# Depthwise convolution after a convolutional recurrence: four copies of y and 128x32 matmuls in place of one y and 64x64 matmuls

**Profile.** One profiled execution on the slowest core, in us unless ns is written; L12 is line 12 of the kernel. 1 busy time (PEld: TensorE's weight loads), 2 busy tenths in 40 slices (PEclk: granted clock), 3 DMA queues, 4 the chain that ended last, 5 costly groups with the idle time before them and its releaser, 6 DMA issues.

```text
span 90.4 us, 2470 instructions
## 1 busy us (share of the span) xinstructions
PE 82.8 (92%) x1024; PEld 70.8 (78%) x1024; DVE 45.6 (50%) x157; ACT 41.2 (46%) x143; POOL 29.1 (32%) x37
## 2 busy tenths in 40 slices
PE   4973999989999999999999999979969999999980
PEld 3652897778787887878888787768849999999970
DVE  4125147686566565665747566599981113122120
ACT  4064447567575775757667575720001113122120
POOL 5958779999999940000000000000000000000000
PEclk9999579999999999999999999999999999999999
DMA  1899999818999999999400000000000033033041
GB/s 29 245 278 228 282 232 330 216 45 134 111 106 121 128 123 103 115 123 127 47 0 0 0 0 0 0 0 7 0 0 0 7 116 116 7 123 123 6 171 62
DMA packets 6074, 8.73 MB, mean 97 GB/s; under 512 B 544, under 2 KB 4656, under 8 KB 5872
## 3 DMA queue, kind: packets, MB, share of 16 engines
q1 hardware_dynamic: 5728, 8.11, 50.1%
q0 software_dynamic: 192, 0.37, 1.7%
q10 hardware_dynamic: 144, 0.10, 0.3%
HBM read 6.66 MB, written 1.92 MB: 95 GB/s over the span
## 4 chain that ended last, share of the span: by engine, by line
PE 73%; DVE 13%; DMA 4%; ACT 4%; issue 2%; DVEq 0%; POOLq 0%
PE p_gates L389 13%; PE p_gates L385 10%; PE p_gates L392 10%; DVE y L352 8%; PE p_skip L404 7%; PE p_hT L398 7%; PE p_dw L467 6%; PE p_gates L467 6%; PE p_skip L467 6%; PE p_hT L467 5%; DMA bnv<-in_bn 4%; PE p_hT L399 4%; ACT L260 1%; DVE bias_of L370 1%; DVE h L338 1%
## 5 line engine op out<-in xcount | busy, mean ns | idle before, releaser
L251 POOL MEMSET toep<- 32x5376 f32 x4 | 18.3, 4572 | 0.2
L328 DVE TENSOR_TENSOR prod<-cell 128x96 f32<-128x96 f32 x32 | 8.5, 267 | 18.0 <-ACT cell L265 18.0
L389 PE MATMUL p_gates<-wg,hT 112*128 112x192 f32 x60 | 17.3, 371 | 0.0
L265 ACT ACTIVATE cell<-p_gates 128x192 f32<-128x192 f32 x32 | 10.5, 329 | 14.4 <-PE p_gates L392 14.4
L385 PE MATMUL p_gates<-wg,xa 128*128 128x192 f32 x64 | 16.7, 347 | 0.0
L392 PE MATMUL p_gates<-wg,xr 112*128 112x192 f32 x64 | 15.9, 333 | 0.6 <-DMA wg<-in_w_gates 0.6
L404 PE MATMUL p_skip<-hT,wk 112*128 112x128 f32 x64 | 12.8, 282 | 0.3 <-ACT hT L275 0.2
L392 PEld LDWEIGHTS p_gates<-wg,xr 112*128 112x128 f32 x64 | 11.3, 193 | 1.1 <-DMA xr<-in_x_r 1.1
L398 PE MATMUL p_hT<-ident,h 128*112 128x128 f32 x32 | 10.2, 320 | 2.0 <-DVE h L338 2.0
L344 DVE TENSOR_TENSOR y_rows<-p_skip,xa 128x128 f32<-128x128 f32 x32 | 11.9, 372 | 0.0
L389 PEld LDWEIGHTS p_gates<-wg,hT 112*128 112x128 f32 x60 | 9.5, 197 | 3.1 <-ACT hT L275 0.3
(11 more groups left out here) (57 smaller groups left out, 93.6 us busy)
## 6 DMA issues: line engine op xcount, KB each, us to landing
toep<-table SPq DMA_DIRECT2D x8, 336.0 KB, 15.1
out<-o_rows SPq DMA_DIRECT2D x5, 256.0 KB, 2.1
xa<-in_x_a SPq DMA_DIRECT2D x1, 1024.0 KB, 11.2
xa<-in_x_a SPq DMA_DIRECT2D x1, 512.0 KB, 6.7
xr<-in_x_r SPq DMA_DIRECT2D x1, 512.0 KB, 12.2
table<-parted SPq DMA_DIRECT2D x1, 336.0 KB, 5.5
xa<-in_x_a SPq DMA_DIRECT2D x2, 128.0 KB, 3.1
xa<-in_x_a SPq DMA_DIRECT2D x1, 256.0 KB, 5.0
```

Source lines behind the costliest of these rows:

```text
L251: pool.memset(toep[32 * q:32 * (q + 1), :, 1 - q % 2], 0.0).then_inc(toep_padded, 1)
L265: nc.scalar.activation(cell[s][:, FEAT:], p_gates[s][:, 0:GATES], ACT.Sigmoid).then_inc(acted[s], 1)
L328: nc.vector.tensor_tensor(prod[s][:, :], cell[s][:, 2 * FEAT:4 * FEAT], cell[s][:, 0:2 * FEAT], ALU.mult).then_inc(multiplied[s], 1)
L389: nc.tensor.matmul(p_gates[s][:, 0:GATES], hT[s][:, :], wg[0:KH, 1, :], start=False, stop=False)
```

**Old kernel.**

- time, median of 3 (lowest to highest): 92.58 us (92.09 to 92.65)
- profiled execution: its time / its span: 92.25 us / 90.4 us
- granted TensorE clock, mean share of full speed: 0.981
- TensorE matmuls busy: 82.8 us (92%)
- VectorE busy: 45.6 us (50%)
- ScalarE busy: 41.2 us (46%)
- GpSimd busy: 29.1 us (32%)
- DMA: 6,074 packets, 8.73 MB

**Task.**

```python
# x: (16, 96, 16, 16). First a masked 1x3 convolution to 192 gates and a recurrence down the 16 rows:
def step(carry, h_row):
    _h, c = carry
    s = conv1d(_h, w1, pad=1) + h_row            # 48 -> 192 channels, 3 taps along x
    o, f, i, g = split(sigmoid(s), 4)
    c = f * c + i * g
    _h = o * tanh(c)
    return (_h, c), _h
y = x + conv1x1(out_h, w_skip * mask_skip) + b_skip      # 48 -> 96 channels
# then seven depthwise convolutions of y, each with its batch norm, summed:
out = bn_eval(dwconv(y, w_lk (13x13), 1), ...)
for w, r in ((5x5, 1), (7x7, 1), (7x7, 2), (3x3, 3), (3x3, 4), (3x3, 5)):
    out = out + bn_eval(dwconv(y, w, r), ...)
```

**Change tried.** It lays y out anew: partitions of `y` are (quarter, row parity, x), its slots are pairs of rows, and quarter k holds the rows shifted by k pairs. During the recurrence each finished pair of rows is transposed in blocks of 32 into `turned`, and DMAs copy it into all four quarters of `y` on the queues of SyncE and GpSimd; the last pair is transposed straight into its home quarter and copied from there. The residual add writes (b, row parity, x). `toep` holds 64 words for each channel and partition, read from a larger table by eight DMAs on two queues, with no part left to zero; GpSimd zeroes the border slots of y instead. The depthwise part has 192 matmuls of 128 rows by 32 columns, two for each channel (moving 128 and 112 columns), accumulated in six banks; VectorE alone evicts. The filler matmuls go from 14 to 2. The matmuls of a third of the channels wait for that third's last pair.

```diff
-CPQ = C // QUADS
-SPARE = 32 - CPQ
-XH = W // 2
-PB = 2 * H
-ROW = XH * B
+HOMES = C // 32
+RP = H // 2
+REACH = 3
+CALLS = 2
+SLOTS = RP + REACH
+NG = C // QUADS
+PER_HOME = NG // HOMES
 K = 13
-HALVES = 2
-NG = CPQ // HALVES
-NB_OUT = NG * HALVES
-SETS = 4
-STORES = ((0, 2), (2, 4), (4, 6), (6, 8), (8, 10), (10, 11), (11, 12))
-REACH = K // 4
-SHIFTS = (0, -1, 1, -2, 2, -3, 3)
-PITCH = K + 1
-HALF = PITCH // 2
-TROWS = 2 * H
-TABLE = TROWS * PITCH
-WINDOW = H * PITCH
-ABOVE = H - 1 - K // 2
+TAPS = K + 4
+SPAN = 2 * W
+WORDS = 2 * CALLS
+PHASE = 2 * SPAN * WORDS
+TABLE = QUADS * PHASE
+RUN = W * WORDS
+ABOVE = W - 1 - K // 2
+BIAS_ROW = 6
+QUAD_ORDER = (0, 2, 1, 3), (2, 0, 3, 1)
+COPIED = ((0, 2), (2, 4), (4, 6), (6, 7))
+ORDER = ((0, 0), (0, 1), (1, 0), (0, 2), (1, 1), (1, 2))
+BANK = 4
+EVACUATED = ((0, 4), (4, 8), (8, 12), (12, 16), (16, 20), (20, 22), (22, 24))
...
-WARM_HOP = 14
+WARM_HOP = 2
...
-        y_rows = sb("y_rows", [128, STREAMS, XH, BS, 2, H])
-
-        y = sb("y", [128, 32, STREAMS, XH, BS])
+        y_rows = [sb(f"y_rows{s}", [C, BS, 2, W]) for s in range(STREAMS)]
+
+        turned = sb("turned", [C, RP - 1, 32, STREAMS, BS])
+
+        y = sb("y", [128, SLOTS, C, STREAMS, BS])
...
-        parted = sb("parted", [C, 2, TROWS, 2, HALF])
-
-        toep = sb("toep", [128, CPQ, 2, WINDOW])
-        o_rows = sb("o_rows", [128, NG, HALVES, ROW])
+        folded = sb("folded", [C, K, TAPS])
+
+        parted = sb("parted", [C, QUADS, 2, SPAN, 2, CALLS])
+
+        toep = sb("toep", [128, C, RUN])
+        o_rows = sb("o_rows", [128, NG, PIX])
...
-        p_out = (p_dw[0], p_hT[0]), (p_dw[1], p_gates[0]), (p_gates[1], p_hT[1]), (p_skip[0], p_skip[1])
+        p_out = p_dw[0], p_dw[1], p_gates[0], p_hT[0], p_gates[1], p_hT[1]
...
+        def load_toep(eng, rp):
+
+            eng.wait_ge(table_stored, 16 * (2 * HOMES - 1))
+            for quad in QUAD_ORDER[rp]:
+                p = 32 * quad + W * rp
+                eng.dma_start(toep[p:p + W], bass.AP(
+                    table.tensor, (QUADS - 1 - quad) * PHASE + rp * SPAN * WORDS,
+                    [[WORDS, W], [TABLE, C], [1, RUN]])).then_inc(toep_loaded[rp], 16)
+
+        def copy_rows(eng, lo, hi, quads):
+
+            for s in range(STREAMS):
+                eng.wait_ge(row_turned[s], hi)
+            for home in range(HOMES):
+                for quad in quads:
+                    k = (quad - home) % QUADS
+                    eng.dma_start(
+                        y[32 * quad:32 * (quad + 1), lo + k:hi + k, 32 * home:32 * (home + 1)].rearrange(
+                            "p r c s b -> p r (c s b)"),
+                        turned[32 * home:32 * (home + 1), lo:hi].rearrange("p r c s b -> p r (c s b)")).then_inc(
+                        y_copied[quads[0] // 2], 16)
+
+        def copy_last(eng, home):
+
+            eng.wait_ge(last_turned[home], STREAMS)
+            for k in range(1, QUADS):
+                quad = (home + k) % QUADS
+                eng.dma_start(
+                    y[32 * quad:32 * (quad + 1), RP - 1 + k, 32 * home:32 * (home + 1)].rearrange(
+                        "p c s b -> p (c s b)"),
+                    y[32 * home:32 * (home + 1), RP - 1, 32 * home:32 * (home + 1)].rearrange(
+                        "p c s b -> p (c s b)")).then_inc(last_copied[home], 16)
...
-            sp.wait_ge(folded_ready, 2)
-            sp.dma_start(table, parted[:, :, :, :, :].rearrange("c x r o e -> c (x r o e)")).then_inc(table_stored, 16)
-            sp.wait_ge(table_stored, 16)
-            for q in range(QUADS):
-                for xp in range(2):
-                    p = 32 * q + H * xp
-                    sp.dma_start(toep[p:p + H, :, q % 2], bass.AP(
-                        table.tensor, (2 * q * CPQ + xp) * TABLE,
-                        [[PITCH, H], [2 * TABLE, CPQ], [1, WINDOW]])).then_inc(toep_loaded, 16)
-
-            for lo, hi in STORES:
-                sp.wait_ge(act_evacuated, hi)
-                sp.wait_ge(dve_evacuated, hi)
+            sp.wait_ge(folded_ready, 4 * CALLS)
+            for home in range(HOMES):
+                rows = slice(32 * home, 32 * (home + 1))
+                for lo, hi, to in ((home, QUADS, 0), (0, home, QUADS - home)):
+                    if hi > lo:
+                        sp.dma_start(table[rows, to * PHASE:(to + hi - lo) * PHASE],
+                                     parted[rows, lo:hi].rearrange("c k r j o a -> c (k r j o a)")).then_inc(
+                            table_stored, 16)
+
+            load_toep(sp, 0)
+            sp.wait_ge(y_padded, 2)
+            for lo, hi in COPIED:
+                copy_rows(sp, lo, hi, (0, 1))
+            for home in (0, 2):
+                copy_last(sp, home)
+
+            for n, (lo, hi) in enumerate(EVACUATED):
+                sp.wait_ge(evacuated, n + 1)
                 sp.dma_start(out[:, lo:hi].rearrange("p g n -> p (g n)"),
-                             o_rows[:, lo:hi].rearrange("p g h n -> p (g h n)")).then_inc(stored, 16)
-            sp.wait_ge(stored, 16 * len(STORES))
+                             o_rows[:, lo:hi].rearrange("p g n -> p (g n)")).then_inc(stored, 16)
+            sp.wait_ge(stored, 16 * len(EVACUATED))
...
-            for xp in range(2):
-                nc.gpsimd.tensor_copy(
-                    parted[:, xp, ABOVE:ABOVE + K].rearrange("c r o e -> c r e o"),
-                    folded[:, :, xp:xp + PITCH].rearrange("c r (e o) -> c r e o", o=2)).then_inc(folded_ready, 1)
-
-
-            pool.wait_ge(folded_ready, 2)
-            for q in range(QUADS):
-                if q:
-                    pool.wait_ge(toep_padded, q)
-                pool.memset(toep[32 * q:32 * (q + 1), :, 1 - q % 2], 0.0).then_inc(toep_padded, 1)
+            for rpo in range(2):
+                for a in range(CALLS):
+                    for rp in range(2):
+                        at = 1 + rp - rpo + 2 * QUADS * a
+                        nc.gpsimd.tensor_copy(
+                            parted[:, :, rp, ABOVE:ABOVE + K, rpo, a],
+                            folded[:, :, at:at + 2 * QUADS - 1:2].rearrange("c x k -> c k x")).then_inc(
+                            folded_ready, 1)
+            for n, lo in enumerate((0, RP)):
+                pool.memset(y[:, lo:lo + REACH], 0.0).then_inc(y_padded, 1)
+            load_toep(pool, 1)
+            pool.wait_ge(y_padded, 2)
+            for lo, hi in COPIED:
+                copy_rows(pool, lo, hi, (2, 3))
...
-            act.wait_ge(bias_ready, 1)
-            for g in range(NG):
-                act.wait_ge(group_done, g + 1)
-                nc.scalar.activation(o_rows[:, g, 0], p_out[g % SETS][0][:, g // SETS * ROW:(g // SETS + 1) * ROW],
-                                     ACT.Identity, bias=bias_g[:, 2 * g:2 * g + 1]).then_inc(act_evacuated, 1)
+            nc.scalar.copy(bias_g[:, :], p_dw[1][:, 0:NG]).then_inc(bias_ready, 1)
+            copy_last(act, 1)
...
-                    y_rows[:, s, :, :, :, t].rearrange("c x b p -> c x p b"),
-                    p_skip[s][:, 0:PIX].rearrange("c (x p b) -> c x p b", p=2, b=BS),
-                    xa[:, t, s].rearrange("c (x p b) -> c x p b", p=2, b=BS), ALU.add).then_inc(y_ready[s], 1)
-
-            def turn(s):
+                    y_rows[s][:, :, t % 2].rearrange("c b x -> c x b"),
+                    p_skip[s][0:C, 0:PIX].rearrange("c (x b) -> c x b", b=BS),
+                    xa[0:C, t, s].rearrange("c (x b) -> c x b", b=BS), ALU.add).then_inc(y_ready[s], 1)
+
+            def turn(s, r):
+
+                dve.wait_ge(y_ready[s], 2 * r + 2)
+                nc.vector.transpose(turned[:, r, :, s].rearrange("p c b -> p b c"),
+                                    y_rows[s][:, :, :, :].rearrange("p b r x -> p b (r x)")).then_inc(
+                    row_turned[s], 1)
+
+            def turn_last(s):
                 dve.wait_ge(y_ready[s], H)
-                nc.vector.transpose(y[:, :, s].rearrange("p i x b -> p (x b) i"),
-                                    y_rows[:, s].rearrange("p x b q t -> p (x b) (q t)")).then_inc(y_turned, 1)
+                for home in range(HOMES):
+                    rows = slice(32 * home, 32 * (home + 1))
+                    nc.vector.transpose(y[rows, RP - 1, rows, s].rearrange("p c b -> p b c"),
+                                        y_rows[s][rows].rearrange("p b r x -> p b (r x)")).then_inc(
+                        last_turned[home], 1)
...
-                if t == 2:
+                    if t % 2 == 0:
+                        turn(s, t // 2 - 1)
+                if t == BIAS_ROW:
...
             for s in range(STREAMS):
                 residual(s, LAST)
-                turn(s)
+                if s == 0:
+                    dve.wait_ge(y_padded, 2)
+                turn_last(s)
             dve.wait_ge(bias_ready, 1)
-            for g in range(NG):
-                dve.wait_ge(group_done, g + 1)
```

(132 more changed lines are left out.)

**Predicted.** TensorE was taken to bound the kernel: 92.6 - 8.7 (matmuls) - 3 (earlier start) + 1 (early transposes) = 82 us, or about 87 us if DMA delays the matmuls. Predicted between them, 85.5 us, range 80 to 97.

**After the run.** New time over old: 1.068, so slower.

The changed kernel took 98.98 us (97.99 to 100.63), the kernel before 92.36 us (92.09 to 92.65): a ratio of 1.068, 95% interval 1.058 to 1.078. It is slower, and outside the predicted range of 80 to 97 us. The profiled execution took 100.63 us, the longest of the four, with a span of 98.8 us.

The account below looks back on a forecast made before the run.

Parts of the forecast that it names:

- The matmuls get cheaper by 8.7 us: Depthwise part: 192 matmuls in place of 336, 48 rounds in 11.5 us, 8.7 us less (6.5 if time goes with moving columns).
- The transposes leave the path, and the part could start near 65 us; the early ones fit into VectorE's waits: Before the depthwise matmuls: start near 65 us, 3 us less; fourteen early transposes, some 0.5 us each, fit VectorE's 18.0 us wait.
- The 1 us allowed for it: Recurrence: loss allowed for the fourteen early transposes placed in VectorE's waits for ScalarE, 1 us.
- The DMA ends between 69 and 73 us: Filter load 27 us, then copies of y 20 to 24 us; matmuls start some 3.5 us later than before, about 87 us.
- Two queues write different partitions at once, so it will be somewhat better: DMA of filters and copies: reason to put the likeliest time between 82 and 87 us.
- The strongest rival, a run costs by its count, 97 us: Filter load: 50 ns a run, filters 38 us, copies end near 82, kernel about 97 us; slower overall given 0.22.

**Why the prediction was wrong.**

The main cause of the measured outcome: the load of the filters (3.1 MB from HBM into `toep`) writes only 16 partitions with each DMA, and in runs of 256 B. That holds all 16 DMA engines at about 100 GB/s, so that the 5.5 MB of new copies of y, which need the same engines, end at 84 us instead of before the last transposes at 64 us. The width is the larger part, and the short runs cost time only on top of it. With the same 3.1 MB in the same 256 B runs, eight DMAs and two queues, but 128 partitions to a DMA, the kernel took 79.4 us instead of 99.0; with 16 partitions and unbroken stretches it took 88.6. Either one alone makes it faster than the kernel before (92.4 us). The two together, each time but 99.0 that of one execution:

| filter load | 256 B runs | unbroken |
|---|---|---|
| 16 partitions a DMA | 99.0 us | 88.6 us |
| 128 partitions a DMA | 79.4 us | 79.2 us |

Point by point:

- **The matmuls get cheaper by 8.7 us.** Right. From the first matmul to the end of the last eviction it was 12.4 us instead of 20.6, 8.2 us less, with some 1.5 us lost in it to the clock (last point). Four 32-column tiles do run side by side: at the full clock 32 records of 128 columns take 0.87 us (69.96 to 70.83 us in the run with wide filter DMAs), 27 ns each, where four 64x64 tiles had about 30 ns. The Trainium skill (TensorEngine Tiling (Array Packing), "Available Configurations" and "Key Properties") lists 128x32 as four tiles that load and multiply independently; by that rule, the trace agrees.
- **The transposes leave the path, and the part could start near 65 us; the early ones fit into VectorE's waits.** Right. The last transposes ended at 64.1 us, and with the row copies left out the matmuls started at 64.85 us, with wide filter DMAs at 63.31. The last pair's transposes took 1.85 us a stream (forecast: 1.5), an early one 0.6 us, and VectorE's wait for ScalarE fell from 18.0 to 10.2 us; the filler matmuls behind the recurrence began at 60.65 us before and 60.71 us after (the forecast had them at 62.81 us, read from a window that left the first ones out). The 1 us allowed for it was not lost.
- **The DMA ends between 69 and 73 us.** This step failed, and with it the forecast. It let the filter load run at its old rate, 117 GB/s, for 27 us, although its runs had shrunk from 896 to 256 B, and the copies at the rate of the input load, 230 to 280 GB/s, for 20 to 24 us: some 47 to 51 us in all, from 22 us. Measured, the stretch was 63 us, from 20.8 to 84 us. With the row copies left out, the filter load alone went from 20 to about 56 us, some 36 us at mostly 86 to 106 GB/s; that leaves some 27 us for the copies, which moved 197 GB/s in the last 10 us, when SyncE's queue was alone. The short runs are most of the miss: with unbroken stretches, still 16 partitions a DMA, the load ran at 111 to 124 GB/s, the matmuls started at 70.97 us and the kernel took 88.6 us, close to this step's 69 to 73 us and its 87 us. So the 117 GB/s already held the price of 16 partitions, unnoticed, and what the sum left out is what 256 B runs cost at that width. The copies were mis-sized as well, in both directions: 197 GB/s in one queue, 306 with both queues busy. And why the old rate was so low was not asked: the input load writes 128 partitions, while the filter load wrote 16 in the kernel before too. That would have shown the way to 79 us.
- **Two queues write different partitions at once, so it will be somewhat better.** Wrong for the load: with unbroken stretches and both queues in flight it stayed at 124 GB/s between 30 and 40 us, at a DMA share of 1.04, so the 16 engines had no room left. The copies did move faster with both queues, 306 GB/s between 50 and 60 us in that run, when SyncE wrote partitions 0 to 63 and GpSimd 64 to 127. In the changed kernel most of SyncE's copies came after GpSimd's, so little of it was had.
- **The strongest rival, a run costs by its count, 97 us.** It came close in time (by its own 50 ns a run and 82 us, some 98) and was half the mechanism. SyncE's packets of 256 B took about 42 ns each at 16 partitions a DMA (2,938 of them held 76.9% of the 16 engines' time from 20 to 30 us) and about 22 ns at 128 (4,692 and 63.4%), so there is no price for a run by itself. Unbroken stretches gave back 10.4 us at 16 partitions a DMA, but 0.2 us at 128.
- **Not foreseen: the clock.** TensorE idled 22.3 us, with 2 filler matmuls in place of 14, and its granted clock fell to 0.50, the 1.2 GHz level. The first 64 records took 3.47 us instead of the 1.96 of the run that started at 63.31 us at the full clock: 1.5 us of the loss.

The Trainium skill has the width as a rule (SBUF — State Buffer, "Door 1: The DMA port swizzle"): 16 partitions reach 4 of SBUF's 16 DMA ports, 104 GB/s measured there, 32 partitions 8 ports and 189 GB/s. By that rule the traces agree in order and roughly in size: 111 to 124 GB/s for 16 partitions with unbroken stretches, 197 GB/s for the copies to 32 in one queue. That it is the ports, and nothing else that changes with the number of partitions, no run here shows by itself. The same page, under "Can I just issue two DMAs to hit both halves?", gives 6% for a second DMA on the other half; here copies in two queues, one on each half, brought 306 GB/s against 197 with one queue, and the measurement decides. The two windows are of different kernels, and no run tells the other half from the second queue.

The order in the queues was tested and is not the cause: with all copies issued by GpSimd, so that none stood behind SyncE's filters, the kernel took 99.45 us, and the wait only moved from the copies to the filters. The row copies themselves are the other half of the cause: without them the kernel took 81.0 us, since the slow filter load then ends before 57 us, under the recurrence.

What stays open: a filter load that is wide and correct was not tried. Both wide runs put filters in wrong places; a table in HBM laid out by quarter would be needed, and its price is not in these numbers.

**What to carry to other kernels.**

Before a rate is taken over from a profile for new traffic, look at how many partitions each DMA writes and how long its runs are. While the same filters were loaded, the DMA moved about 95 GB/s with 16 partitions and 256 B runs, 111 to 124 with 16 partitions and unbroken stretches, 190 with 128 partitions and 256 B runs, and 247 with both. A slow transfer that is hidden today still holds the DMA engines, and traffic added beside it has to share them, whichever queue issues it: with the copies in two queues or in one the matmuls could start only at 84 or 81 us. So widen the old transfer before adding the new. And a load cut into packets of 256 B lost against a queue with larger ones, since the engines took turns by packet and not by byte.

**What the runs showed of the hardware that was not expected.**

- Two queues got as many packets as each other in two windows of 10 us: 717 and 717, then 744 and 744, for 0.18 and 1.96 MB, and 0.19 and 2.03 MB. Earlier in the same run it was 254 and 187.
- The same strided load goes in packets of 256 B from SyncE and of some 3.6 KB from GpSimd.
- The length of the runs and the width of the DMA are not independent: 10.4 us at 16 partitions, 0.2 us at 128. A packet of 256 B took about 42 ns of a DMA engine in the narrow load and about 22 ns in the wide one.
- 128 and 112 moving columns in 32-column tiles cost 0.87 and 0.77 us for 32 records, in the ratio of their columns.
